# Graph attention: the three bf16 parts of an operand read in place from float32 arrays, and one compare of 64 moved from VectorE to ScalarE

## What was changed

`g` is no longer a bf16 array. It is the upper 16 bits of every float32 in an array `g_rest` of three layers: the values, what is left after their upper halves are subtracted, and what is left after that again. No instruction casts; TensorE reads the halves at a stride of two bf16 elements. The factored values of the next pair are made at step 14 as before, and the two subtracts and a copy come between the pairs. Of 64 compares in a pair VectorE does 24 in place of 25.

```diff
-DVE_SHARE = 25, 64
+DVE_SHARE = 24, 64
...
-        g = aux[:, 0:T * C3].bitcast(BF16).rearrange("p (t e q c) -> p t e q c", t=T, e=2, q=3)
-        g_next = aux[:, T * C3:2 * T * C3].bitcast(BF16).rearrange("p (t e q c) -> p t e q c", t=T, e=2, q=3)
+        g_rest = aux[:, 0:3 * 2 * T * C].rearrange("p (q t e c) -> p q t e c", q=3, t=T, e=2)
+        def upper(f32):
+            return f32.bitcast(BF16).rearrange("p (n u) -> p n u", u=2)[:, :, 1]
+        g = upper(aux[:, 0:3 * 2 * T * C]).rearrange("p (q t e c) -> p t e q c", q=3, t=T, e=2)
...
+        def take_upper(eng, q, val):
+            n = 2 * T * C
+            return eng.tensor_tensor(aux[:, (q + 1) * n:(q + 2) * n], val, upper(val), ALU.subtract)
...
-            def cast_next(pr, q):
-                act.wait_ge(g_left, 6 * pr + 4 + q)
-                ins = nc.scalar.activation(g_next[:, :, :, q, :], g_val[:, :, :, :], ACT.Copy)
-                ins.then_inc(g_cast if q < 2 else g_made, 1)
...
-                        if casts and k in (18, 24, 30):
-                            cast_next(pr, (k - 18) // 6)
...
-                                                g[:, jt, e, :, :].rearrange("p q c -> p (q c)"),
+                                                g[:, jt, e, :, :],
...
-                                                g[:, j, :, :, D + 1:C].rearrange("p e q c -> p (e q) c"),
+                                                g[:, j, :, :, D + 1:C],
...
-                dve.wait_ge(g_made, pr)
-                v.tensor_copy(aux[:, 0:T * C3].bitcast(BF16), aux[:, T * C3:2 * T * C3].bitcast(BF16)).then_inc(g_loaded, 1)
+                chain.wait()
+                val = low_part[8]
+                chain(take_upper(v, 0, val))
+                v.tensor_copy(aux[:, 0:2 * T * C], val)
+                chain.wait()
+                take_upper(v, 1, aux[:, 2 * T * C:2 * 2 * T * C]).then_inc(g_loaded, 1)
...
-                if k in (21, 27):
-                    q = (k - 21) // 6
-                    dve.wait_ge(g_cast, 2 * pr + q + 1)
-                    v.tensor_tensor(g_val[:, :, :, :], g_val[:, :, :, :], g_next[:, :, :, q, :], ALU.subtract).then_inc(g_left, 1)
```

More of the change, by code:

```diff
@@ L223, in graph_layers @@
         sd_free = sem("sd_free")
-        g_made = sem("g_made")
         g_loaded = sem("g_loaded")
-        g_left = sem("g_left")
-        g_cast = sem("g_cast")
         x1_back = sem("x1_back")
@@ L323, in buffer_free, with weigh @@
             return STEPS * pr + user + 1 + RING
[L325 to L340, removed]
+        def weigh(eng, chain, pr, dst):
+            fh = feat[:, :, bass.ds(pr * 2 * D, 2 * D)].rearrange("p t (e d) -> p t e d", e=2)
+            for m, o in ((1, 0), (3, D + 1)):
+                fm = fac[:, m, :, bass.ds(pr * 2, 2)]
+                chain(eng.tensor_tensor(dst[:, :, :, o:o + D], fh, fm.unsqueeze(3).to_broadcast([P, T, 2, D]), ALU.mult))
+                chain(eng.tensor_copy(dst[:, :, :, o + D], fm))
+        def take_upper(eng, q, val):
+            n = 2 * T * C
+            return eng.tensor_tensor(aux[:, (q + 1) * n:(q + 2) * n], val, upper(val), ALU.subtract)
         def combine(eng, chain, pr, part):
@@ L563, in _, with pair_masks @@
             na = sum(not on_dve(k) for k in range(STEPS))
-            def cast_next(pr, q):
-                act.wait_ge(g_left, 6 * pr + 4 + q)
-                ins = nc.scalar.activation(g_next[:, :, :, q, :], g_val[:, :, :, :], ACT.Copy)
-                ins.then_inc(g_cast if q < 2 else g_made, 1)
-            def pair_masks(pr, casts):
+            def pair_masks(pr):
                 chain.do(nc.scalar.activation(k_cur, n_cols[:, 1, bass.ds(2 * pr, 2), :].rearrange("p h t -> p (h t)"), ACT.Copy))
@@ L588, in _ @@
                 chain.body(pr, 1)
-                pair_masks(pr, True)
+                pair_masks(pr)
                 chain.end(PAIRS - 1)
-            pair_masks(PAIRS - 1, False)
+            pair_masks(PAIRS - 1)
             def copy_xt(j):
@@ L730, in _ @@
                             pe.sem_inc(pe_passed, 1)
-                        last = nc.tensor.matmul(bank[SUM_BANKS[e][it // PER_BANK]][:, c0:c0 + C3], m8[:, it * P:(it + 1) * P],
-                                                g[:, jt, e, :, :].rearrange("p q c -> p (q c)"),
+                        last = nc.tensor.matmul(bank[SUM_BANKS[e][it // PER_BANK]][:, c0:c0 + C3].rearrange("p (q c) -> p q c", q=3), m8[:, it * P:(it + 1) * P],
+                                                g[:, jt, e, :, :],
                                                 start=(jt == 0 and it % PER_BANK == 0), stop=(jt == T - 1), skip_group_check=True)
@@ L738, in _ @@
                     for j in range(k % 2 * HALF, k % 2 * HALF + HALF):
-                        last = nc.tensor.matmul(bank[4 + t // 2 % 2][:, t % 2 * C3:(t % 2 + 1) * C3].rearrange("p (m c) -> p m c", c=D + 1),
+                        last = nc.tensor.matmul(bank[4 + t // 2 % 2][:, t % 2 * C3:(t % 2 + 1) * C3].rearrange("p (e q c) -> p e q c", e=2, q=3),
                                                 adj8[:, j, t * P:(t + 1) * P].bitcast(FP8),
-                                                g[:, j, :, :, D + 1:C].rearrange("p e q c -> p (e q) c"),
+                                                g[:, j, :, :, D + 1:C],
                                                 start=(j == 0), stop=(j == T - 1))
@@ L1015, in _ @@
             dve.wait_ge(exp_out, 1)
[L1016 to L1019, removed]
+            weigh(v, chain, 0, g_rest[:, 0, :, :, :])
+            chain.wait()
+            chain.do(take_upper(v, 0, aux[:, 0:2 * T * C]))
+            take_upper(v, 1, aux[:, 2 * T * C:2 * 2 * T * C]).then_inc(g_loaded, 1)
             dve.wait_ge(exp_out, 2)
@@ L1024, in make_next @@
                 if k == 14:
[L1025 to L1029, removed]
-                if k in (21, 27):
-                    q = (k - 21) // 6
-                    dve.wait_ge(g_cast, 2 * pr + q + 1)
-                    v.tensor_tensor(g_val[:, :, :, :], g_val[:, :, :, :], g_next[:, :, :, q, :], ALU.subtract).then_inc(g_left, 1)
+                    weigh(v, chain, pr + 1, g_val)
             def combine_last(pr, k):
@@ L1040, in _ @@
             with dve.Fori(0, PAIRS - 1) as pr:
-                chain.body(pr, 2 * 3 + 5)
+                chain.body(pr, 2 * 3 + 5 + 5)
                 steps(pr, 12, STEPS + 1, also=lambda k: make_next(pr, k))
```

## The program it belongs to

```python
feats = (X @ W).reshape(-1, H, D)
scores = a_self.T[:, :, None] + a_neigh.T[:, None, :]
scores = leaky_relu(scores, negative_slope=0.2)
scores = scores + (-10000000000.0 * (1.0 - A))[None, :, :]
attn = softmax(scores, axis=-1)
out = einsum('hij,jhd->ihd', attn, feats)
```

## Baseline

| what | value |
|---|---|
| time, median of 3 runs | 1131.54 us (1129.65 to 1132.31) |
| the profiled execution | 1134.77 us, span 1133.0 us |
| ScalarE busy, whole span | 902.4 us (80%) |
| VectorE busy, whole span | 948.4 us (84%) |
| TensorE busy, whole span | 832.5 us (73%) |
| 400 to 500 us (100.00 us): ScalarE, VectorE, TensorE | 99.30, 99.80, 69.58 us |
| 690 to 800 us (110.00 us): ScalarE, VectorE, TensorE | 102.24, 109.87, 74.01 us |
| compares on ScalarE (L581) | 108 + 48, means 3696 and 3694 ns |
| compares on VectorE (L971) | 100, mean 2347 ns |
| ANDs on VectorE (L962) | 208 + 48, means 1247 and 1224 ns |

### Profiler output for the unedited kernel

The page is one execution under the profiler, slowest core; times in us unless marked ns, Lnnn a source line. Parts: engine busy times, 40 slices in busy tenths (PEclk is TensorE's granted clock), DMA queues, the critical chain, the costliest instruction groups (busy, mean ns, idle before and its releaser), DMA issues.

```text
span 1133.0 us, 37566 instructions
## 1 busy us (share of the span) xinstructions
PE 832.5 (73%) x16888; PEld 759.6 (67%) x16888; DVE 948.4 (84%) x1055; ACT 902.4 (80%) x510; POOL 88.5 (8%) x270
## 2 busy tenths in 40 slices
PE   4666675466676666675777665767569999999996
PEld 4666664266676666675767665767548888887885
DVE  3564546689999999999999999999877777679898
ACT  3434343499999999999999997999649787977885
POOL 1444441000000000000000004010000000000000
PEclk8988987678889788888887887889859999999999
DMA  9999990410200202002010020010000000000001
GB/s 334 416 416 416 416 410 31 126 58 3 77 3 3 78 3 76 3 3 77 3 42 38 2 78 3 3 45 3 2 1 1 1 1 1 1 1 1 1 6 33
DMA packets 21885, 90.97 MB, mean 80 GB/s; under 512 B 11232, under 2 KB 11488, under 8 KB 12512
## 3 DMA queue, kind: packets, MB, share of 16 engines
q1 hardware_dynamic: 20832, 88.35, 19.9%
q10 hardware_dynamic: 896, 0.20, 0.1%
HBM read 86.31 MB, written 2.23 MB: 78 GB/s over the span
## 4 chain that ended last, share of the span: by engine, by line
DVE 35%; PE 25%; DMA 14%; issue 13%; ACT 12%; SPq 1%; DVEq 1%; ACTq 0%; POOL 0%; POOLq 0%
PE bank L768 18%; DMA big<-in_adj_dram 13%; DVE big L971 11%; DVE big L962 10%; ACT big L581 7%; ACT low L581 4%; DVE adj L823 2%; DVE ring L1066 2%; PE bank L731 2%; PE bank L782 2%; DVE low L962 1%; DVE low L941 1%; PE bank L779 1%; DVE low L950 1%; PE bank L713 1%
## 5 line engine op out<-in xcount | busy, mean ns | idle before, releaser
L581 ACT ACTIVATE big<-big,low 128x4096 fp8e4<-128x4096 f32 x108 | 394.6, 3696 | 13.1 <-PE bank L731 8.1
L731 PE MATMUL bank<-low,big 128*128 128x54 bf16 x6656 | 242.6, 197 | 149.2 <-DVE big L962 148.3
L731 PEld LDWEIGHTS bank<-low,big 128*128 128x128 fp8e4 x6656 | 223.6, 104 | 157.1 <-issue 157.0
L962 DVE TENSOR_TENSOR big<-big,adj 128x1024 int32<-128x1024 int32 x208 | 254.2, 1247 | 8.1 <-ACT big L581 5.8
L768 PE MATMUL bank<-ring,rhs 128*128 128x512 f32 x1024 | 245.2, 395 | 3.4 <-DVE ring L1066 2.4
L604 ACT ACTIVATE ring<-adj 128x2048 fp32r<-128x2048 fp8e4 x112 | 209.0, 1910 | 33.1 <-PE bank L768 33.1
L971 DVE TENSOR_SCALAR big<-big,low 128x4096 uint8<-128x4096 f32 x100 | 234.7, 2347 | 0.7 <-DVE low L988 0.7
L768 PEld LDWEIGHTS bank<-ring,rhs 128*128 128x128 f32 x1024 | 189.4, 188 | 46.4 <-DVE ring L1066 6.5
L1066 DVE CAST ring<-adj 128x2048 fp32r<-128x2048 fp8e4 x144 | 173.9, 1223 | 40.0 <-PE bank L768 39.2
L581 ACT ACTIVATE low<-big,low 128x4096 fp8e4<-128x4096 f32 x48 | 177.3, 3694 | 0.0
L739 PE MATMUL bank<-low,adj 128*128 128x54 bf16 x4096 | 174.3, 199 | 0.0
(11 more groups left out here) (132 smaller groups left out, 517.4 us busy)
## 6 DMA issues: line engine op xcount, KB each, us to landing
big<-in_adj_dram SPq DMA_DIRECT2D x64, 1024.0 KB, 12.7
big<-scratch_rows SPq DMA_DIRECT2D x7, 2048.0 KB, 8.5
big<-scratch_rows SPq DMA_DIRECT2D x4, 512.0 KB, 4.5
feat<-in_x_dram SPq DMA_DIRECT2D x2, 512.0 KB, 5.8
scratch_x<-big SPq DMA_DIRECT2D x4, 256.0 KB, 3.4
big<-scratch_x SPq DMA_DIRECT2D x1, 1024.0 KB, 5.3
out_dram<-feat SPq DMA_DIRECT2D x8, 128.0 KB, 2.0
scratch_rows<-big SPq DMA_DIRECT2D x8, 16.0 KB
```

The source lines that it names most:

```text
L581: nc.scalar.activation(mask[k % RING].bitcast(FP8), s_row[e], ACT.Sigmoid, bias=k_cur[:, k:k + 1], scale=STEP, saturate=False).then_inc(cm ...
L731: last = nc.tensor.matmul(bank[SUM_BANKS[e][it // PER_BANK]][:, c0:c0 + C3], m8[:, it * P:(it + 1) * P], g[:, jt, e, :, :].rearrange("p q ...
L962: v.tensor_tensor(m32, m32, a32, ALU.bitwise_and).then_inc(mask_ready, 1)
```

## Forecast, written ahead of the run

ScalarE was taken to set the attention stage's pace, VectorE close behind. Work 4.8, relief -2 and changes of pairs 3 x 0.5 gave 4.3 us slower: 1135.8 us, range 1131.0 to 1141.0.

## On the chip

The kernel now needs 0.83% more time.

The changed kernel takes 1142.24 us (median of 6 runs, 1138.04 to 1143.18) against 1131.92 us for the kernel before in its 6 runs (1129.65 to 1133.76): a ratio of 1.0083, 95% interval 1.0067 to 1.0099. It is 10.3 us slower, outside the range of the forecast.

What follows compares the result with a forecast made beforehand.

Steps and rivals of the forecast that it cites:

- The work: ScalarE in the attention stage: four more compares, 14.4 us, less nine casts, 9.6 us, make 4.8 us more.
- the price of the longer chain between the pairs: At each of three changes of pairs, operands ready about 2.7 us later, partly hidden: 0 to 1.5 us added.
- about 1 us of slack: At a change of pairs, ScalarE's compare at 383.83 needs a buffer TensorE frees near 382.8, so delay is partly hidden.
- the relief of the last pair: VectorE loses a 2.35 us compare; in the last pair this wins back 1 to 3 us of ScalarE's 7.5 us waits.
- The strongest way to the other side: Last pair bound by VectorE alone, changes of pairs hidden: about 1130 us; faster by over 0.2% had chance 0.12.
- The reads at a stride of two: TensorE reads its moving operand at a stride of two: no cost, since it is busy only about 70% of the stage.

## Review

### Why the prediction was wrong: the side was right, the waits were mis-sized

- **The main cause: ScalarE sets the pace of the attention stage, and the change gave it 4.8 us more work and about 5 us more waiting; the kernel took 1142.24 us in place of 1131.92.** The work: 160 compares in place of 156 and no casts in place of 9, which the prediction priced at 14.4 - 9.6 = 4.8 us. That price holds. The new split alone on the old kernel took 1146.25 us, 14.1 us more than the kernel before; the changed kernel with 25 of 64 compares on VectorE again took 1131.14 us, 11.1 us less than with 24; and with the two subtracts moved out of the way the changed kernel took 1136.78 us, 4.6 us above the 1132.19 us that the kernel before took beside it.
- **The step that failed: the price of the longer chain between the pairs.** The prediction gave 0 to 1.5 us to each of the three changes of pairs, 1.5 us in all; the waits of ScalarE behind them grew by 6.0 us. Its reason was that the first compare on ScalarE that needs a buffer freed in the new pair had about 1 us of slack. (It was 1.5 us: the matmuls that free the buffer ended at 381.02 + 1.34 = 382.36 us, and the compare started at 383.83.) That compare indeed did not wait in the second pair, where 0.4 us of the slack was left, and waited 0.45 us in the third. But VectorE starts the ANDs of the pair 2.2 us later (the prediction had 2.7), and it has almost no gap in the 40 us from there on (39.57 of 40.00 us busy). So it carries the delay along, and ScalarE runs out of free buffers 12 to 31 us after that first compare as well. The early waits of ScalarE on TensorE were 1.43 + 1.01 us in the second pair, 0.45 + 1.99 in the third and 1.70 in the last; before, there were 0.36 and 0.18 us in the second and third. With the two subtracts at steps 21 and 27 in place of the change of pairs these waits were gone and the kernel took 5.5 us less: this is the second half of the loss, shown by moving two instructions.
- **Also mis-sized: the relief of the last pair.** The prediction took 2 us off, because VectorE has a compare less where ScalarE had waited 7.5 us for it. Those late waits fell by 1.0 us, from 4.71 + 2.83 to 6.04 + 0.54 us, and with the new early wait of 1.70 us ScalarE waited 8.2 us in that pair. The wait of 6.04 us ends at 710.66 us, right after VectorE took 4.97 us for a compare and 5.73 us for two ANDs; elsewhere the compare takes 2.35 us, and so do the two ANDs. In that time GpSimd divides the finished heads (698.24 to 707.43 us). The Trainium skill, "SBUF — State Buffer", section "SBUF: two separate sides", says that VectorE and GpSimd share a pair of ports, and that of two instructions that need it the first holds it for its whole length while the other is blocked. The stretched compare and ANDs agree with that, but no run here took GpSimd's work away, so this cause is not shown.
- **The sum.** 4.8 us of work, 6.0 us of early waits and 1.0 us won back make 9.8 us of the 10.3 us measured. In the profiled stage ScalarE's busy time rose by 5.5 us (573.2 to 578.7) and its idle time by 5.2, which make the 10.7 us by which the stage grew. The prediction had 4.8 + 1.5 - 2 = 4.3.
- **The strongest way to the other side** was a last pair bound by VectorE alone and changes of pairs that stay hidden, about 1130 us. Neither came about: the last pair grew by 4.6 us, the second and third by 2.6 and 3.0.
- **The reads at a stride of two** were forecast to cost no time. They don't cost the kernel any that can be seen: with packed operands in the changed kernel it took 1142.24 us as well. The reason given, that TensorE is busy 70% of the stage, leaves out that the matmuls became slower (32 in 1.12 us in place of 0.97 at the full clock); TensorE waited for VectorE's ANDs all the same.

### What to carry to other kernels

Two engines that are each almost fully busy over a stage may still take turns in setting its pace: look at windows within one period, and put extra work where its engine has gaps, not at the start where the other engines already wait for it. Here the same two subtracts cost 5.5 us between the pairs and nothing that can be seen within them. A delay at a boundary with a small ring of buffers can show up where the ring runs dry, here 12 to 31 us later; slack at the first user is no proof that it is hidden. When work is moved from one balanced engine to another, price it on the engine that receives it: here casts worth 9.6 us were removed and compares worth 14.4 us added.

### What the runs showed of the hardware

At a granted clock of 1.00 (2.4 GHz) 32 matmuls with 54 moving columns take 1.12 us when the bf16 operand is read at a stride of two, and 0.97 us when it is packed, 35 and 30 ns each. From the first matmul of a step to the first of the next, over 48 matmuls, it is 1.49 us (398.82 to 400.31) against 1.25 us (401.53 to 402.78), 31 and 26 ns each: 5 ns by either count. At a granted clock of 0.50 (1.2 GHz) the strided read shows no such cost: 32 take 1.60 us in the kernel before, packed (378.88 us), and 1.60 us in the kernel after (395.55 us). The Trainium skill, "SBUF — State Buffer", section "Door 1: The DMA port swizzle", says that bf16 may be strided by up to 8 elements for free. At the full clock the two traces differ from that, by 5 ns a matmul, and the measurement decides; at half the clock they agree with it.
